# Reordered loads and down additions, and a projection bias added by GpSimd, in a transformer layer on 8 cores

**Profiler page.** One profiled execution on the slowest core, in us unless ns is written; L12 is line 12 of the kernel. 1 busy time (PEld: TensorE's weight loads), 2 busy tenths in 40 slices (PEclk: granted clock), 3 DMA queues, 4 the chain that ended last, 5 costly groups with the idle time before them and its releaser, 6 DMA issues.

```text
span 3782.7 us, 90445 instructions; the slowest of 8 cores (3738.5 to 3782.7 us)
## 1 busy us (share of the span) xinstructions
PE 3518.6 (93%) x34498; PEld 1952.6 (52%) x34498; DVE 2677.4 (71%) x3545; ACT 1509.5 (40%) x1922; POOL 1177.6 (31%) x1634
## 2 busy tenths in 40 slices
PE   5999999998898979999999999999999999999997
PEld 4777777766776534444444444444444444444442
DVE  2444348887788667787777877877777777777773
ACT  2555553323333333344334433443344334433441
POOL 1111112333333123343334333433343334333433
PEclk9999999999999989999999999999999999999998
DMA  8666755556656656777677767786767777867776
GB/s 174 199 192 200 214 182 174 183 188 197 187 165 182 205 134 167 175 174 173 158 176 185 182 171 174 174 186 166 178 167 180 171 176 173 189 164 177 164 178 173
DMA packets 504167, 674.14 MB, mean 178 GB/s; under 512 B 364160, under 2 KB 364416, under 8 KB 501888
## 3 DMA queue, kind: packets, MB, share of 16 engines
q0 software_dynamic: 108720, 366.04, 35.9%
q1 hardware_dynamic: 395024, 302.32, 32.5%
HBM read 501.49 MB, written 89.13 MB: 156 GB/s over the span
## 4 chain that ended last, share of the span: by engine, by line
PE 65%; DMA 11%; DVE 9%; DVEq 8%; issue 5%; ACT 1%; SPq 1%; POOL 0%; ACTq 0%; POOLq 0%
PE pp L682 30%; PE pp L705 14%; PE pp L551 12%; PE pp L630 5%; DMA xk<-xnb 5%; DVE m L1122 2%; DMA ring<-wdn_scr 2%; DVE q L1021 2%; DMA xnb<-xnew_scr 1%; DMA x_ln<-x 1%; DVEq L1120 1%; DVEq L1020 1%; DVEq L1147 1%; PE pp L533 1%; DVE T L1097 1%
## 5 line engine op out<-in xcount | busy, mean ns | idle before, releaser
L705 PE MATMUL pp<-ring,dA 128*128 128x512 fp8e4 x3584 | 882.2, 382 | 88.8 <-DVE outb L1148 38.3
L682 PE MATMUL pp<-wgu,xk 128*128 128x512 fp8e4 x4096 | 948.9, 380 | 0.0
L483 POOL DMA_DIRECT2D ring<-wdn_scr x896 | 496.1, 555 | 1109.5 <-PE pp L705 990.5
L551 PE MATMUL pp<-xn_fm,wqkv_sb 128*64 128x256 bf16 x6144 | 756.7, 280 | 16.4 <-issue 11.7
L553 PE MATMUL pp<-xn_fm,wqkv_sb 128*64 128x256 bf16 x6144 | 757.5, 280 | 6.2 <-issue 6.2
L682 PE MATMUL pp<-wgu,xS 128*128 128x512 fp8e4 x3072 | 731.3, 383 | 29.5 <-DVE T L1097 19.3
L551 PEld LDWEIGHTS pp<-xn_fm,wqkv_sb 128*64 128x64 bf16 x6144 | 661.3, 112 | 72.5 <-issue 48.0
L553 PEld LDWEIGHTS pp<-xn_fm,wqkv_sb 128*64 128x64 bf16 x6144 | 661.4, 112 | 8.7 <-issue 8.7
L682 PEld LDWEIGHTS pp<-wgu,xk 128*128 128x128 f16 x4096 | 400.6, 98 | 485.4 <-issue 5.2
L705 PEld LDWEIGHTS pp<-ring,dA 128*128 128x128 f16 x3584 | 347.9, 98 | 537.3 <-issue 138.5
L682 PEld LDWEIGHTS pp<-wgu,xS 128*128 128x128 f16 x3072 | 301.4, 99 | 403.7 <-issue 57.0
(11 more groups left out here) (104 smaller groups left out, 3307.9 us busy)
## 6 DMA issues: line engine op xcount, KB each, us to landing
ring<-wdn_scr POOLq DMA_DIRECT2D x896, 256.0 KB, 4.5
x_ln<-x SPq DMA_DIRECT2D x64, 512.0 KB, 6.6
stage<-wuT POOLq DMA_DIRECT2D x64, 512.0 KB, 4.8
stage<-wgT POOLq DMA_DIRECT2D x64, 512.0 KB, 5.2
x_res<-x SPq DMA_DIRECT2D x64, 512.0 KB, 10.6
stage<-wdT POOLq DMA_DIRECT2D x64, 512.0 KB, 4.6
xnew_scr<-x_res SPq DMA_DIRECT2D x64, 512.0 KB, 5.9
xnb<-xnew_scr SPq DMA_DIRECT2D x64, 512.0 KB, 4.1
```

Source lines behind the costliest of these rows:

```text
L483: g.dma_start(out=ring[w % 6][:], in_=wdn_h[DN_OPERAND[h // 4], :, 4 * (h % 4):4 * (h % 4) + 4, :].rearrange("p m f -> p (m f)")).then_inc ...
L551: t.matmul(bank[0:64, hh * 256:(hh + 1) * 256], w, xf[:, m * 512:m * 512 + 256], start=(m == 0), stop=(m == 7))
L682: ins = t.matmul(bank[:, h * 512:(h + 1) * 512], row[:, m * 128:(m + 1) * 128], w[:, m * 512:(m + 1) * 512], start=(m == 0 and i in (0, 1, ...
L705: ins = t.matmul(P[4 + i % 2][:], rows[i][:, m * 128:(m + 1) * 128], ring[w % 6][:, (m % 4) * 512:(m % 4 + 1) * 512], start=(m == 0 and i ...
```

**Timings so far.**

| | before |
|---|---|
| time, median of 3 runs (range) | 3774.08 us (3773.49 to 3843.24) |
| the profiled execution's own time | 3784.93 us |
| its span on the slowest core (all cores) | 3782.7 us (3738.5 to 3782.7) |
| TensorE busy | 3518.6 us, 93% of the span |
| VectorE busy | 2677.4 us, 71% |
| ScalarE busy | 1509.5 us, 40% |
| GpSimd busy | 1177.6 us, 31% |
| TensorE idle in the first 40 us | 35.77 us (busy 4.23) |
| TensorE idle from 1320 to 1440 us, the passage to the feed-forward half | 28.47 us (busy 91.53, granted clock 0.89) |

**Reference program.**

```python
x = L0_attn_x                                   # [32, 2048, 1024] f32
# attention over the heads of each token
qkv = layernorm(x) @ Wqkv.T                     # 16 heads, q, k, v of 64 each
scores = einsum('bnhd,bngd->bnhg', q, k) / 8.0
out = einsum('bnhg,bngd->bnhd', softmax(scores), v)
x = x + out.reshape(b, n, -1) @ Wproj.T + bproj
# feed-forward: ternary weights, activations rounded to 8 bits per token
h = silu(bitlinear(layernorm(x), w_gate)) * bitlinear(layernorm(x), w_up)   # 4096 wide
x = x + bitlinear(h, w_down)
# bitlinear(x, w) = act_quant(x) @ weight_quant(w).T
#   weight_quant: scale = 1 / mean|w|; clip(round(w * scale), -1, 1) / scale
#   act_quant:    scale = 127 / max|x| per token; round(x * scale) / scale
```

**Patch.** The projection's bias is no longer added by two matmuls at the end of each projection group; GpSimd adds a broadcast copy of it to the residual rows before VectorE adds the projection to them. At the start GpSimd issues one weight load, then the first normalisation steps with the second load between them, then the others. In the feed-forward half the third and fourth token blocks are prepared earlier, the first down addition, an output load and a normalisation step take other places, and DN_FILL gives other counts.

```diff
@@ -39,7 +39,7 @@
 
 GU_OPERAND = (0, 1, 3, 4, 5, 6, 2)
 DN_OPERAND = (0, 1, 3, 5, 4, 6, 2)
-DN_FILL = ((0, 0, 0, 0, 0, 0, 0), (0, 6, 4, 6, 4, 6, 6), (0, 0, 5, 7, 7, 7, 8), (6, 6, 6, 7, 7, 7, 7))
+DN_FILL = ((0, 0, 0, 0, 0, 0, 0), (0, 6, 4, 6, 4, 6, 6), (0, 0, 0, 8, 8, 8, 8), (7, 7, 7, 7, 7, 7, 6))
 
 QUANT_SLOTS = (1, 4, 6, 8, 10, 12, 13, 15, 16, 18, 19)
 
@@ -243,8 +239,6 @@
 
                 if k == 0:
                     sync.wait_ge(SM["t_xnT"], 8 * nt)
-                if k == 2:
-                    sync.wait_ge(SM["t_qkv"], 24 * nt)
                 sync.wait_ge(SM["a_xf"], k + 1)
                 if k >= 4:
                     sync.wait_ge(SM["t_gu"], 28 * (k // 2 - 1))
@@ -298,7 +292,6 @@
             sync.dma_start(out=c_id[:], in_=ident_h).then_inc(SM["s_const"], 16)
             sync.dma_start(out=c_mask[:], in_=mask_h).then_inc(SM["s_const"], 16)
             sync.dma_start(out=c_ones[:], in_=ones_h).then_inc(SM["s_const"], 16)
-            sync.dma_start(out=c_first[:], in_=first_h).then_inc(SM["s_const"], 16)
             for s in range(1, NSUB):
                 load_ln(0, s)
             for it in range(nt + 1):
@@ -331,6 +324,8 @@
                             sync.wait_ge(SM[f"s_qo{p}"], 16 * stores_in_slot(p, NQ))
                         sync.wait_ge(SM["s_tq"], 32 * 16)
                         load_gu(3)
+                        xq_transpose(2)
+                        load_xn(3)
                         sync.wait_ge(SM["t_S"], 2 * nt)
                         load_gu(4)
                     if it >= 1 and c in (12, 17):
@@ -353,12 +348,14 @@
                     store_out(p - 2, 1)
                     store_out(p - 2, 0)
                 if p >= 1:
-                    for i in range(1, 8):
+                    for i in range(1, 3):
                         hq_transpose(p - 1, i)
                     load_out(p - 1, 0)
+                    for i in range(3, 8):
+                        hq_transpose(p - 1, i)
                     load_out(p - 1, 1)
                 for k in (2 * p + 2, 2 * p + 3):
-                    if k < ntot:
+                    if 2 < k < ntot:
                         xq_transpose(k)
                         if k + 1 < ntot:
                             load_xn(k + 1)
@@ -437,19 +434,18 @@
                 g.tensor_tensor(lns[:, 12 + s:13 + s], lns[:, 8 + s:9 + s], c_nhalf[:, 0:1], ALU.pow).then_inc(SM["g_rs1"], 1)
 
             g.memset(c_nhalf[:], -0.5)
-            g.memset(c_bias[:], 0.0).then_inc(SM["g_zero"], 1)
             g.drain()
-            for j in range(3):
-                load_wqkv(j)
-            for s in range(NSUB):
-                rstd_first(s)
-            for j in range(3, 6):
+            load_wqkv(0)
+            rstd_first(0)
+            rstd_first(1)
+            load_wqkv(1)
+            rstd_first(2)
+            rstd_first(3)
+            for j in range(2, 6):
                 load_wqkv(j)
             g.dma_start(out=wproj[0:64, :].rearrange("d (h f) -> d h f", h=16),
                         in_=wprojT_h.rearrange("(h d) f -> d h f", d=64)).then_inc(SM["s_wp"], 16)
-            g.wait_ge(SM["g_zero"], 1)
-            for row in (0, 64):
-                g.dma_start(out=c_bias[row:row + 1, :], in_=bproj_h).then_inc(SM["s_bias"], 16)
+            g.dma_start(out=c_bias[:], in_=bproj_h.broadcast_to([128, D])).then_inc(SM["s_bias"], 16)
             if nt > 1:
                 rstd(1)
             stage_load(0)
@@ -460,8 +456,16 @@
                 g.wait_ge(SM["v_st2"], k + 1)
                 g.tensor_tensor(ln2[:, L + 3:L + 4], ln2[:, L + 2:L + 3], c_nhalf[:, 0:1], ALU.pow).then_inc(SM["g_rs"], 1)
 
+            def add_bias(a, s):
+                if a == 0 and s == 0:
+                    g.wait_ge(SM["s_bias"], 16)
+                g.wait_ge(SM[f"s_xr{s}"], 16 * (a + 1))
+                g.tensor_tensor(x_res[s][:], x_res[s][:], c_bias[:], ALU.add).then_inc(SM["g_xb"], 1)
+
             for it in range(nt + 1):
                 for c in range(24):
+                    if it >= 1 and c in (1, 2, 4, 5):
+                        add_bias(it - 1, (1, 2, 4, 5).index(c))
                     if n0 <= it < n1:
                         for p in slot_pieces(it, c, np1, n0, SUM_SLOTS):
                             g.wait_ge(SM["a_abs"], p + 1)
@@ -475,6 +479,8 @@
                         rstd_ffn(0)
                     if it == nt - 1 and c == 15:
                         rstd_ffn(1)
+                    if it == nt - 1 and c == 23:
+                        rstd_ffn(2)
             def load_ring(j, h):
 
                 w = 28 * j + h
@@ -505,15 +511,15 @@
                         h_scale_round(j, i)
                     for h in range(6, 8):
                         load_ring(j, h)
-                if 2 * p + 2 < ntot:
+                if 1 <= p < npair - 1:
                     rstd_ffn(2 * p + 2)
                 if p >= 1:
-                    for h in range(8, 14):
+                    for h in range(8, 18):
                         load_ring(j, h)
-                if 2 * p + 3 < ntot:
+                if p < npair - 1:
                     rstd_ffn(2 * p + 3)
                 if p >= 1:
-                    for h in range(14, 28):
+                    for h in range(18, 28):
                         load_ring(j, h)
                 if p < npair:
                     for h in range(6):
@@ -616,7 +622,6 @@
                 if a == 0 and half == 0 and pc == 0:
                     t.wait_ge(SM["s_wp"], 16)
                     t.wait_ge(SM["s_wp2"], 16)
-                    t.wait_ge(SM["s_bias"], 32)
                 if half == 0 and pc == 0:
                     t.wait_ge(SM["a_Vt"], 8 * (a + 1))
                 else:
@@ -627,13 +632,9 @@
                 for h in range(16):
                     for bp in range(2):
                         rows = slice(64 * bp, 64 * bp + 64)
-                        t.matmul(P[4 + bp][:], attn_fm[half][rows, h * 128:(h + 1) * 128],
+                        ins = t.matmul(P[4 + bp][:], attn_fm[half][rows, h * 128:(h + 1) * 128],
                                  wproj[rows, h * 1024 + pc * 512:h * 1024 + (pc + 1) * 512],
-                                 start=(h == 0), stop=False)
-                for bp in range(2):
-                    rows = slice(64 * bp, 64 * bp + 64)
-                    ins = t.matmul(P[4 + bp][:], c_first[rows, :], c_bias[rows, pc * 512:(pc + 1) * 512],
-                                   start=False, stop=True)
+                                 start=(h == 0), stop=(h == 15))
                 ins.then_inc(SM["t_pj"], 1)
 
             def product(n, i):
@@ -709,7 +710,7 @@
                     if m % 4 == 3:
                         ins.then_inc(SM["t_dh"], 1)
 
-            t.wait_ge(SM["s_const"], 64)
+            t.wait_ge(SM["s_const"], 48)
             for g in range(8):
                 xnT(0, g)
             for it in range(nt):
@@ -879,6 +880,7 @@
                 if g in (1, 3):
                     expo(a, 1, g // 2)
             take_p1(0)
+            x_round(2)
             for g in range(4, 8):
                 vT_ev(a, g)
             av_ev(a, 0, 0)
@@ -911,9 +913,7 @@
                     h_round(j, 7)
                 silu_0(n)
                 if u == 1 and 2 * p + 2 < ntot:
-                    x_round(2 * p + 2)
-                if u == 2 and p == 0:
-                    x_round(3)
+                    x_round(2 * p + 2 if p else 3)
                 silu_1(n)
                 if u == 0 and p >= 1:
                     h_round(j, 3)
@@ -987,8 +987,7 @@
 
             def pj_ev(a, half, pc):
                 v.wait_ge(SM["t_pj"], 4 * a + 2 * half + pc + 1)
-                for bp in range(2):
-                    v.wait_ge(SM[f"s_xr{2 * half + bp}"], 16 * (a + 1))
+                v.wait_ge(SM["g_xb"], 4 * a + 2 * half + 2)
                 for bp in range(2):
                     xs = x_res[2 * half + bp][:, pc * 512:(pc + 1) * 512]
                     TT(xs, P[4 + bp][:], xs, ALU.add).then_inc(SM["v_pe"], 1)
@@ -1204,7 +1203,10 @@
                         ln_stats(1)
                     if it == nt - 1 and c == 17:
                         act_quant(1)
+                    if it == nt - 1 and c == 22:
+                        ln_stats(2)
             x_sums(0)
+            act_quant(2)
             a = nt - 1
             soft1(a, 1, 0)
             soft1(a, 1, 1)
@@ -1228,9 +1230,6 @@
                 j = p - 1
                 if u == 2 and p >= 1:
                     s2_sum(j)
-                    add_out(j, 0)
-                if u == 2 and p == 0 and ntot > 3:
-                    ln_stats(3)
                 if u == 3:
                     if p >= 1:
                         add_out(j, 3)
@@ -1239,11 +1238,9 @@
                         act_quant(2 * p + 3)
                 up_1(n)
                 if u == 1 and 2 * p + 2 < ntot:
-                    ln_stats(2 * p + 2)
-                    act_quant(2 * p + 2)
```

(19 more changed lines are left out.)

**Effect.** Change in run time: -0.99%.

| | before | after |
|---|---|---|
| time, median of 13 runs each | 3791.48 us | 3742.89 us |
| range | 3773.49 to 4238.37 us | 3729.92 to 4170.27 us |
| the profiled execution's own time | 3784.93 us | 3742.89 us |
| its span on the slowest core (all cores) | 3782.7 us (3738.5 to 3782.7) | 3740.9 us (3710.9 to 3740.9) |
| VectorE busy | 2677.4 us | 2739.3 us |

The ratio is 0.9901, with a 95% interval of 0.9876 to 0.9926, so the change makes the kernel 1.0% faster. The medians hold some executions in which the granted clock fell on a whole die; the ratio here, and the times and ratios of the experiments, leave these out.

What follows compares the result with a forecast made beforehand. The prediction took TensorE, 93% busy, as the limit. Its terms, 14.5 + 15 + 28 + 20 + 15 = 92 us gained, less about 10 us for new waits, led to 3692 us, range 3655 to 3735.

Steps and rivals of the forecast that it cites:

- The bias: Projection: 128 bias matmuls leave TensorE's path, about 14.5 us gained; GpSimd's 64 additions replace them, early enough to be ready.
- The start: Kernel start: with one weight load ahead of the rows instead of three, rows come some 15 us earlier, all gained.
- The loop: Feed-forward loop: about 28 us of TensorE's waits for output additions go, and about 20 us for down weights in the ring.
- The passage: Passage into the loop: token rows 2 and 3 prepared earlier, so about 15 us of waits for T and xS go.
- The price for new waits: About 10 us off the gain: output load between transposes feeding down products; VectorE may await token rows in last attention tile.
- the way to the other side: Loop: output load delays later transposes 4 us in each of 31 pairs, about 3806 us; slower by over 2%: 0.03.

**Why the prediction was wrong.**

The change made the kernel 1.0% faster, 3743 us, where 3692 us were forecast. The main cause of the gap is one term, the bias: GpSimd's additions hold up VectorE's softmax products, and the attention half became 54.9 us longer (1220.5 to 1275.4 us), where the forecast took 14.5 us off. The main cause of the gain is the feed-forward loop, which became 64.0 us shorter (2372.1 to 2308.1 us from the first to the last down matmul); with the loop's part of the change alone the kernel was 1.8% faster, ratio 0.9817. The other terms came to 89.9 us, where the forecast had 78 less 10 for new waits, so they hid 22 us of the bias term's miss of 69.

**The bias: the wrong sign.** The prediction put it that 128 matmuls leave TensorE's path for 14.5 us, and that GpSimd's 64 additions take their place "on an engine that was 31% busy, early enough to be ready". The matmuls did leave, and the additions were ready in time: TensorE's waits for the rows that they add to (x_res) are 10.7 us for 11.1. The step that failed is to take a busy share for room. While GpSimd adds, VectorE's product into p_sb (the softmax weights), which reads two tiles in SBUF, stands still: 5.75 us at the worst for 0.69. VectorE's busy time grew by 61.9 us with the same number of instructions, and TensorE waited 52.3 us for evictions that stood behind these products in VectorE's list, where it had waited 4.6 us. On the mean of the cores TensorE's idle time in the attention half grew by 47.1 us. The rest is busy time, 7.9 us more with 128 matmuls less, at a granted clock of 0.958 over this half for 0.979 before.

With the bias put back into the matmuls and all the rest of the change kept, the attention half took 1218.2 and 1221.1 us in two executions, and the kernel 3680.64 to 3696.58 us; with GpSimd's bias alone the kernel was 1.3% slower. That the kernel without GpSimd's additions lands on the 3692 us of the forecast is luck: it keeps the bias matmuls, which the forecast counted as 14.5 us gained, and the loop gives more than was forecast. With the bias in the matmuls and GpSimd writing zeros in the same slots instead of adding, no p_sb product took over 1.6 us, which is also the longest without the zeros.

The collision is systematic, not bad luck. In the tiles that quantize weights GpSimd waits for VectorE's quantized rows before it stores them or loads the next, and its bias additions come right after; VectorE goes on from the same rows to the p_sb products. One event releases both: on the slowest core each of the eight tiles with quantization has a p_sb product of over 3.8 us, and on the mean of the cores these tiles took 679.3 us against 631.9 and 635.0 without the additions.

A sign of it stood in the trace of the kernel before. The sums of the transposed rows (xS, two inputs in SBUF) take 0.43 us when GpSimd only issues loads, and 1.15 us when it works on the hidden rows, by the timeline of before:

```profile
1377.29 7.24 POOL L492 TENSOR_SCALAR m<-m,ln 128x1024 f32<-128x1024 f32 x6 [1.54 <-DVE ln L1134]
1377.53 1.15 DVE L1080 TENSOR_TENSOR xS<-xk,xk 128x512 f16<-128x512 f16 x1 [0.35 <-issue]
...
2734.69 0.43 DVE L1080 TENSOR_TENSOR xS<-xk,xk 128x512 f16<-128x512 f16 x1 [5.30 <-DMA xk<-xnb]
```

The Trainium skill says the same in "SBUF — State Buffer", section "Who interferes with whom": a VectorE instruction with two SBUF inputs contends with a GpSimd instruction that reads SBUF, not with one that only writes it. The traces agree on both halves: up to 5.75 us beside additions, and up to 1.6 us beside zero fills that write only, as without them. The prediction had not drawn on it.

**The start: nearly right.** The prediction was 15 us from putting one weight load ahead of the rows instead of three. The first q, k, v matmul came 12.1 us earlier (39.9 to 27.8 us).

**The loop: the two terms right, a third left out.** The prediction added 28 us for TensorE's waits for the output additions and 20 us for those for the ring, 48 in all. On the mean of the cores these waits fell from 37.7 and 24.1 us to 9.9 and 1.9, by 50.0. All of TensorE's idle time in the loop fell by 48.5 us (87.1 to 38.5): waits for dA fell by 6.7 us, and short waits for T took back 8.8. Why these came is not shown. The other 15.5 us of the 64.0, which the sum left out, are busy time (2285.2 to 2269.7 us for the same matmuls). A part of it is the clock after a wait. One ring wait of before in TensorE's timeline, and the stretches around it (busy us and count by engine, then the granted clock, DMA share and GB/s):

```profile
1816.42 1.01 PE L705 MATMUL pp<-ring,dA 128*128 128x512 fp8e4 x2 [4.94 <-DMA ring<-wdn_scr]
1817.23 3.62 PE L682 MATMUL pp<-wgu,xS 128*128 128x512 fp8e4 x8
```

```profile
1816.00:1822.00 6.00, 5.58 (x14) 1.98 (x15) 0.71 (x1) 1.00 (x1) 0.00 (x0) 0.50 0.44 178
1822.00:1840.00 18.00, 18.00 (x85) 8.19 (x84) 11.66 (x18) 4.09 (x5) 5.68 (x10) 1.00 0.65 153
```

After 4.94 us of waiting the granted clock is 0.50, the lower of its two levels, 1.2 GHz, and eight matmuls take 3.62 us where they otherwise take 1.89. So such a wait costs more than its own length. But over the whole loop the granted clock only rose from 0.992 to 0.994, which is about 5 us of full speed as an estimate from these two; what the rest of the 15.5 us is stays open.

**The passage: right in sum, by luck.** The prediction was 15 us for the waits for T and xS, and the passage became 13.8 us shorter. On the mean of the cores those two waits fell from 23.2 to 1.7 us, but 14.0 us of new ones came for v_th (3.6 to 17.6), and 6.2 us of busy time went (94.1 to 87.9, with the granted clock at 0.877 before and 0.909 after), which the prediction didn't count. ScalarE's evictions to v_th stand behind an exponential that waits for VectorE, and VectorE now prepares the third block first and meets GpSimd's last four additions while it does. Without the additions, with the bias back in the matmuls, the waits for v_th were 12.4 and 13.1 us in two executions, so the rest of the change costs most of it and the additions some 5 us.

**The price for new waits, and the way to the other side.** About 10 us were taken off for new waits. The feared delay of the transposes by the output load, 4 us in each of 31 pairs, did not come: TensorE's waits for the transposed rows (dA by DMA) were 12.6 us before, 5.2 us after and 18.3 us with the loop's part of the change alone, in two or three waits each, and all of these stand in the last 60 us of the kernel, none between pairs. What brought time back was nowhere in that list.

**What to carry to other kernels.**

Before work is moved to an engine that has time, look in the trace at what the neighbours do while that engine runs the same kind of instruction: a row whose longest time is far above its median, or one instruction that takes 0.43 us here and 1.15 us there, can be the sign of a shared resource that no busy share shows. A part that takes work off the critical engine can still lose, so price the parts of a change one by one; here one of them cost about 55 us and hid most of the gain of the others. Here the two in-order lists waited for the same event, and they met in every one of the eight tiles: look for such pairs.

**What the runs showed of the hardware.**

A blocked VectorE instruction can stand through more than one GpSimd instruction: the softmax product of 5.75 us stood through a subtraction of 1.11 us and two additions of 4.20 us together, which followed each other without a gap. Nor is it only the one that starts second: at 562.59 us of after a product began 0.65 us ahead of two additions, while GpSimd was issuing loads, and took 5.44 us. But in the passage the two engines took turns: each of these VectorE instructions ended 0.3 to 0.6 us after one of four additions that followed each other without a gap, and three of them before the last addition was over.

```profile
1312.65 9.15 POOL L463 TENSOR_TENSOR x_res<-x_res,c_bias 128x1024 f32<-128x1024 f32 x4
1313.27 2.05 DVE L974 TENSOR_TENSOR p_sb<-sm,smx 128x512 bf16<-128x512 f32 x1
...
1316.03 1.55 DVE L1079 TENSOR_TENSOR xS<-xk,xk 128x512 f16<-128x512 f16 x1
1317.65 2.18 DVE L1081 TENSOR_TENSOR xk<-xk 128x512 f16<-128x512 f16 x1
1319.91 2.18 DVE L1083 TENSOR_TENSOR xS<-xk,xk 128x512 f16<-128x512 f16 x1
```

What decides between the two is not shown. Not only instructions with two tiles as inputs are held up: with the additions in other slots, VectorE's TENSOR_SCALAR on four elements for each partition took 1301 ns on average, for 215 without them. Others went on undisturbed beside the additions on the same core: reductions of a softmax tile 0.68 us (0.67 alone), the normalisation statistics 0.68 us (0.68 alone), transposes 0.71 us (0.71 alone), and sums with one input in PSUM 0.69 us (0.69 alone).
